# Gate and q/k products in 128x32 tiles, stages reordered, and the layer norm's small steps moved between engines

## The diff under test

- q/k: instead of one product with a 128x128 weight tile over 512 columns, eight products with 128x32 weight tiles over 128 columns, each group of 32 output partitions holding one pair of token tiles. They land in `za` instead of `zb`. ScalarE takes them out with six instructions (four for q on 32 partitions x 128, two for k on 128x128, with a scale column that is 1 or 0) instead of three over 512 columns. The biases come as columns that VectorE makes by a transposition at the start.
- Gate: instead of four products with the tokens as 128x128 weights and 16 columns of `gate2`, four with `gate2` as a 128x32 weight tile over 128 columns of tokens. A VectorE transposition (`gate_turned`) brings the logits back to tokens by partition.
- Layer norm: the mean (sum times 1/64) goes from VectorE to GpSimd; the variance step on VectorE is dropped, its 1/64 goes into ScalarE's Square as a scale of 1/8, and epsilon is a 65th column that the sum of squares takes in.
- Order: the gate product stands before hidden products 2 and 3 on TensorE; the first norm's transposition stands behind the values' product `o_product`, in stage 1 instead of 2, and its copy on ScalarE stands between Gelu 2 and Gelu 3 instead of after Gelu 5. The second `y_transpose` uses `zb` and follows the first one, and VectorE adds both outputs ahead of `weighted(c, 1)`.

```diff
@@ scalar: copy of q and k, square
-                nc.scalar.activation(sq[n][:, :, :], xc[n][:, :, :], ACT.Square).then_inc(sq_ready[n], 1)
+                nc.scalar.activation(sq[n][:, :, 0:CH], xc[n][:, :, :], ACT.Square, scale=1.0 / ROOT_CH).then_inc(sq_ready[n], 1)
...
-                nc.scalar.activation(q_t[0:WIDTH + QK, :, :], zb[0:WIDTH + QK, :], ACT.Identity,
-                                     bias=bqk[0:WIDTH + QK, :])
+                for j in range(PAIRS_T):
+                    rows = slice(j * WIDTH, (j + 1) * WIDTH)
+                    nc.scalar.activation(q_t[rows, j, :], bank[rows, 0:P], ACT.Identity, bias=bias_cols[rows, 0, 0:1])
                 for half in range(2):
-                    at, frm = half * WIDTH, (2 + half) * WIDTH
-                    last = nc.scalar.activation(k_t[half][at:at + QK, :, :], zb[frm:frm + QK, :], ACT.Identity,
-                                                bias=bqk[frm:frm + QK, :])
+                    last = nc.scalar.activation(k_t[half][:, :], bank[:, P:2 * P], ACT.Identity,
+                                                bias=bias_cols[:, 1 + half, 0:1], scale=bias_cols[:, 3 + half, 0:1])
@@ scalar: body
                 if c.exists():
                     hidden(c, 2)
+                if a.exists():
+                    first_norm_copied(a)
+                if c.exists():
                     hidden(c, 3)
                 if s.exists():
                     score_exp(s)
...
                     hidden(c, 5)
-                if a.exists():
-                    first_norm_copied(a)
@@ gpsimd: center, inverse_root
+                wait(pool, sums_ready[n], img.m + 1)
+                pool.tensor_tensor(mean[n][:, :], s_sum[n][:, :], one_over_ch[:, :], ALU.mult).then_inc(ln_mean[n], 1)
...
-                pool.tensor_tensor(rstd[n][:, :], var[n][:, :], minus_half[:, :], ALU.pow).then_inc(rstd_ready[n], 1)
+                pool.tensor_tensor(rstd[n][:, :], s_sq[n][:, :], minus_half[:, :], ALU.pow).then_inc(rstd_ready[n], 1)
@@ vector: gate, body (after)
+            def gate_turned(img):
+                wait(dve, gate_done, img.m + 1)
+                wait(dve, route_step, ROUTE_STEPS * (img.m - 1) + 1)
+                nc.vector.transpose(lg_rows[:, :, :].rearrange("p f c -> p (f c)"), zb[:, 0:P]).then_inc(lg_turned, 1)
...
+                if z.exists():
+                    norm_squares(1, z)
+                if b.exists():
+                    second_choice(b)
+                    both_choices(b)
...
+                if y.exists() and not is_last(y):
+                    output_first(y, 0)
+                if y.exists() and not is_last(y):
+                    output_first(y, 1)
+                if y.exists() and not is_last(y):
+                    output_second(y, 0)
+                if y.exists() and not is_last(y):
+                    output_second(y, 1)
+                if c.exists():
+                    weighted(c, 1)
@@ tensor: products
-                mm(zb[:, :], wqk[:, :], xt[:, :, :]).then_inc(qk_done, 1)
+                for n in range(2):
+                    for j in range(PAIRS_T):
+                        last = mm(bank[j * WIDTH:(j + 1) * WIDTH, n * P:(n + 1) * P], wqk[:, n, :], xt[:, j, :])
+                last.then_inc(qk_done, 1)
...
-                for j in range(PAIRS_T):
-                    last = mm(zb[:, j * 2 * EXPERTS:(j + 1) * 2 * EXPERTS], x2t[img.par][:, j * P:(j + 1) * P],
-                              gate2[:, :])
+                tokens = x2t[img.par][:, :].rearrange("p (j q) -> p j q", q=P)
+                for r in range(QUADS):
+                    rows = slice(r * WIDTH, (r + 1) * WIDTH)
+                    last = mm(zb[rows, 0:P], gate2[:, :], tokens[:, :, rows])
@@ tensor: body
                     score_product(s)
+                if b.exists():
+                    gate_product(b)
...
-                if b.exists():
-                    gate_product(b)
                 if z.exists():
                     if s.exists():
                         wait(pe, soft_shifted, s.m + 1)
                     o_product(z)
+                if a.exists():
+                    wait(pe, lg_turned, b.m + 1)
+                    first_norm_transposed(a)
                 if c.exists():
                     pair_product(c, 0)
...
-                if a.exists():
-                    wait(pe, route_step, ROUTE_STEPS * b.m + 1)
-                    first_norm_transposed(a)
...
-                    wait(pe, gy_added, ADDS * (y.m + 1) - 1)
+                    wait(pe, gy_added, ADDS * (y.m + 1))
...
                     y_transpose(y, 0)
+                    if a.exists():
+                        wait(pe, xt_ready, a.m + 1)
+                    elif b.exists():
+                        wait(pe, lg_turned, b.m + 1)
+                    y_transpose(y, 1)
```

More of the change, by code:

```diff
@@ L38 @@
 ROUTE_STEPS, SOFT_STEPS = 15, 2
+BIAS_COLS = 5
+ROOT_CH = 8.0
 KEEP_START = 18
@@ L110, in metaformer_kernel @@
         ident = sb("ident", [P, P])
-        wqk = sb("wqk", [P, P])
-        bqk = sb("bqk", [P, 1])
+        wqk = sb("wqk", [P, 2, WIDTH])
+        bias_rows = sb("bias_rows", [P, BIAS_COLS, WIDTH])
+        bias_cols = sb("bias_cols", [P, BIAS_COLS, WIDTH])
         wv2 = sb("wv2", [P, 2, CH])
         bv_all = sb("bv_all", [P, CH])
-        gate2 = sb("gate2", [P, 2 * EXPERTS])
+        gate2 = sb("gate2", [P, WIDTH])
         gb_all = sb("gb_all", [P, EXPERTS])
@@ L121, in metaformer_kernel @@
         minus_half = sb("minus_half", [P, TILES])
+        one_over_ch = sb("one_over_ch", [P, TILES])
         rank = sb("rank", [P, EXPERTS])
@@ L127, in metaformer_kernel @@
         xc = [sb(f"xc{n}", [P, TILES, CH]) for n in (1, 2)]
-        sq = [sb(f"sq{n}", [P, TILES, CH]) for n in (1, 2)]
+        sq = [sb(f"sq{n}", [P, TILES, CH + 1]) for n in (1, 2)]
         s_sum = [sb(f"s_sum{n}", [P, TILES]) for n in (1, 2)]
@@ L131, in metaformer_kernel @@
         s_sq = [sb(f"s_sq{n}", [P, TILES]) for n in (1, 2)]
-        var = [sb(f"var{n}", [P, TILES]) for n in (1, 2)]
         rstd = [sb(f"rstd{n}", [P, TILES]) for n in (1, 2)]
@@ L137, in metaformer_kernel @@
         q_t = sb("q_t", [P, PAIRS_T, P])
-        k_t = [sb(f"k_t{n}", [P, PAIRS_T, P]) for n in range(2)]
+        k_t = [sb(f"k_t{n}", [P, P]) for n in range(2)]
         sc_max = sb("sc_max", [P, TILES])
@@ L147, in metaformer_kernel @@
         x2t = [sb(f"x2t{n}", [P, PAIRS_T * P]) for n in range(2)]
+        lg_rows = sb("lg_rows", [P, PAIRS_T, WIDTH])
         lg1 = sb("lg1", [P, TILES, EXPERTS])
@@ L186, in metaformer_kernel @@
         sqs_ready = [sem(f"sqs_ready{n}") for n in (1, 2)]
-        ln_var = [sem(f"ln_var{n}") for n in (1, 2)]
         rstd_ready = [sem(f"rstd_ready{n}") for n in (1, 2)]
@@ L197, in metaformer_kernel @@
         x2_done, x2t_ready = sem("x2_done"), sem("x2t_ready")
-        gate_done, route_step, gate_exp = sem("gate_done"), sem("route_step"), sem("gate_exp")
+        gate_done, lg_turned, route_step, gate_exp = sem("gate_done"), sem("lg_turned"), sem("route_step"), sem("gate_exp")
+        bias_placed, bias_ready = sem("bias_placed"), sem("bias_ready")
         cw_ready, cwt_ready = sem("cw_ready"), sem("cwt_ready")
@@ L205, in metaformer_kernel @@
         fold_ready, tail_weighted, tail_added = sem("fold_ready"), sem("tail_weighted"), sem("tail_added")
-        W_DMAS, GATE_DMAS, EARLY_DMAS, PLACED_DMAS = 5, 3, 1, 10
-        CONSTANTS = 1 + EXPERTS + 1 + 4
-        ZEROED = 5
+        W_DMAS, GATE_DMAS, EARLY_DMAS, PLACED_DMAS, BIAS_DMAS = 5, 3, 1, 6, 3
+        CONSTANTS = 1 + EXPERTS + 1 + 2 + 3
+        ZEROED = 7
         CW_STORES = 16 * QUADS
@@ L223, in _ @@
             for half in range(2):
-                rows = slice(half * CH, (half + 1) * CH)
[L225 to L229, removed]
+                rows, at = slice(half * CH, (half + 1) * CH), slice(half * QK, (half + 1) * QK)
+                sp.dma_start(wqk[rows, 0, at], wq).then_inc(w_placed, 16)
+                sp.dma_start(wqk[rows, 1, at], wk).then_inc(w_placed, 16)
+                sp.dma_start(bias_rows[:, 1 + half, at], bk.unsqueeze(0).to_broadcast([P, QK])).then_inc(bias_placed, 16)
+            sp.dma_start(bias_rows[:, 0, 0:2 * QK].rearrange("p (h c) -> p h c", h=2),
+                         bq.unsqueeze(0).unsqueeze(0).to_broadcast([P, 2, QK])).then_inc(bias_placed, 16)
+            for half in range(2):
+                rows = slice(half * CH, (half + 1) * CH)
                 sp.dma_start(wv2[rows, half, :], wv).then_inc(w_placed, 16)
@@ L282, in _ @@
         def _(pool):
-            pool.memset(wqk[:, :], 0.0).then_inc(zeroed, 1)
+            pool.memset(wqk[:, :, :], 0.0).then_inc(zeroed, 1)
             pool.memset(wv2[:, :, :], 0.0).then_inc(zeroed, 1)
-            pool.memset(bqk[:, :], 0.0).then_inc(zeroed, 1)
+            pool.memset(bias_rows[:, :, :], 0.0).then_inc(zeroed, 1)
             pool.memset(gate2[:, :], 0.0).then_inc(zeroed, 1)
@@ L289, in _ @@
```

(155 more changed lines are left out.)

24 lines of the change are left out of this document (3 added, 21 removed).

## The computation

```python
def _ln(v, eps):                       # over the 64 channels
    m, s = mean(v, -1), var(v, -1)
    return (v - m) / sqrt(s + eps)
# attention inside each image row of 32 pixels
y = _ln(x, 1e-6)
q, k, v = y @ Wq + bq, y @ Wk + bk, y @ Wv + bv      # 64 -> 8, 8, 64
x = x + softmax(einsum('bhwd,bhvd->bhwv', q, k)) @ v
# mixture of experts, 8 experts, the two largest gates
t = _ln(x, 1e-5)
probs = softmax(t @ gate_w + gate_b)                 # 64 -> 8
cw = probs kept at its top 2, zero elsewhere
out = x + sum_e cw[:, e] * (gelu(t @ W1[e] + b1[e]) @ W2[e] + b2[e])   # 64 -> 128 -> 64
```

## Where the time went without the edit

| what | value |
|---|---|
| median of 3 executions | 392.69 us (390.7 to 394.89) |
| profiled execution, its own time | 394.45 us |
| span of its trace | 392.7 us |
| TensorE busy | 373.6 us, 95% |
| VectorE busy | 305.9 us, 78% |
| ScalarE busy | 258.2 us, 66% |
| GpSimd busy | 264.5 us, 67% |
| share of the chain that ended last: TensorE | 82% |
| Gelu out of `ps_h`, L436 | x128, 1110 ns each |
| hidden product, L938, `ps_h` | x512 instructions, 616 ns each |
| pair product, L938, `ps_y` | x504 instructions, 608 ns each |
| q and k out of `zb`, L453 | 8x512, x32, 681 ns each |
| `rstd` (power -0.5) on GpSimd, L313 | x32, 1645 ns each |

### Profiler output for the unedited kernel

The page is one execution under the profiler, slowest core; times in us unless marked ns, Lnnn a source line. Parts: engine busy times, 40 slices in busy tenths (PEclk is TensorE's granted clock), DMA queues, the critical chain, the costliest instruction groups (busy, mean ns, idle before and its releaser), DMA issues.

```text
span 392.7 us, 9064 instructions
## 1 busy us (share of the span) xinstructions
PE 373.6 (95%) x2984; PEld 182.5 (46%) x2984; DVE 305.9 (78%) x691; ACT 258.2 (66%) x320; POOL 264.5 (67%) x242
## 2 busy tenths in 40 slices
PE   5778898899999999999999999999999999999996
PEld 5567443434445353534444443545344454433334
DVE  2358969997888979797898979797998779676644
ACT  1435869646877767676778767676768775657450
POOL 5757368678687688868687778778586645572541
PEclk9989999999999999999999999999999999999999
DMA  4991062173709173553709091644618091829382
GB/s 110 167 220 27 0 152 67 48 172 84 163 5 219 26 177 65 124 120 89 155 7 234 8 204 37 139 106 106 141 48 198 5 213 34 195 53 232 74 177 53
DMA packets 43947, 43.69 MB, mean 111 GB/s; under 512 B 31633, under 2 KB 35729, under 8 KB 43921
## 3 DMA queue, kind: packets, MB, share of 16 engines
q1 hardware_dynamic: 42736, 43.06, 49.4%
q10 hardware_dynamic: 1184, 0.30, 0.3%
HBM read 38.62 MB, written 4.72 MB: 110 GB/s over the span
## 4 chain that ended last, share of the span: by engine, by line
PE 82%; DVE 7%; issue 4%; POOL 4%; DMA 1%; ACT 1%; DVEq 0%; POOLq 0%; ACTq 0%
PE ps_h L938 29%; PE ps_y L938 29%; PE za L938 10%; PE zb L938 7%; PE za L990 4%; PE zb L1029 2%; PE zb L996 2%; POOL rstd L313 2%; DMA resid<-in_x 1%; DVE probs_t L713 1%; POOL xc L306 1%; DVE xn L719 1%; POOL resid L318 1%; DVE gy L774 1%; DVE s_sum L567 1%
## 5 line engine op out<-in xcount | busy, mean ns | idle before, releaser
L436 ACT ACTIVATE h<-ps_h,b_col 128x1024 f32<-128x1024 f32 x128 | 138.2, 1110 | 95.8 <-PE ps_h L938 95.7
L352 POOL TENSOR_TENSOR acc<-acc,gy 128x512 f32<-128x512 f32 x93 | 116.8, 1278 | 47.6 <-DVE gy L774 47.6
L938 PE MATMUL ps_h<-x2t,w_sb 64*128 64x512 f32 x512 | 128.0, 616 | 0.6 <-ACT h L436 0.6
L938 PE MATMUL ps_y<-h,w_sb 128*64 128x512 f32 x504 | 122.9, 608 | 2.0 <-DVE gy L774 1.1
L774 DVE SCALAR_TENSOR_TENSOR gy<-ps_y,b_col,cw_all 128x1024 f32<-128x1024 f32 x47 | 60.1, 1279 | 25.2 <-PE ps_y L938 22.7
L938 PEld LDWEIGHTS ps_h<-x2t,w_sb 64*128 64x128 f32 x512 | 43.8, 186 | 72.9 <-issue 66.1
L313 POOL TENSOR_TENSOR rstd<-var,minus_half 128x8 f32<-128x8 f32 x32 | 52.6, 1645 | 31.4 <-DVE var L583 31.3
L938 PEld LDWEIGHTS ps_y<-h,w_sb 128*64 128x64 f32 x504 | 31.9, 137 | 49.0 <-issue 44.4
L306 POOL TENSOR_TENSOR xc<-resid,mean 128x512 f32<-128x512 f32 x32 | 32.9, 1042 | 30.3 <-issue 15.3
L713 DVE STREAM_TRANSPOSE probs_t<-probs 32x256 f32<-32x256 f32 x64 | 27.8, 434 | 0.7
L567 DVE TENSOR_REDUCE s_sum<-resid 128x8 f32<-128x512 f32 (+1 forms) x32 | 21.7, 679 | 8.2 <-DMA resid<-in_x 7.9
(11 more groups left out here) (83 smaller groups left out, 483.1 us busy)
## 6 DMA issues: line engine op xcount, KB each, us to landing
cw_all<-cw_rows SPq DMA_DIRECT2D x128, 256.0 KB, 5.7
out<-resid SPq DMA_DIRECT2D x15, 256.0 KB, 6.9
cw_rows<-cw_t SPq DMA_DIRECT2D x64, 8.0 KB, 1.4
w_sb<-in_L_ffn_W SPq DMA_DIRECT2D x3, 256.0 KB, 5.2
resid<-in_x SPq DMA_DIRECT2D x1, 512.0 KB, 4.8
resid<-in_x SPq DMA_DIRECT2D x1, 256.0 KB, 4.3
resid<-in_x ACTq DMA_DIRECT2D x1, 256.0 KB, 4.8
out<-resid SPq DMA_DIRECT2D x2, 128.0 KB, 2.0
```

The source lines that it names most:

```text
L352: pool.tensor_tensor(acc[img.par][:, at], acc[img.par][:, at], gy[:, pair % 2, at], ALU.add)\
L436: nc.scalar.activation(h[:, slot, :], ps_h[:, slot % 2, :], ACT.Gelu, bias=b1_col[:, e:e + 1])\
L938: return nc.tensor.matmul(*args, start=True, stop=True)
```

## Forecast, written ahead of the run

The prediction took TensorE to bound the steady state, with the new order's loop at about 21.9 us per image; gains of about 2 us each from full passes, last passes and pipeline filling gave 387 us, range 375 to 397.

## Measured

The kernel now needs 0.63% less time.

| | before | after |
|---|---|---|
| median of 20 executions | 393.44 us (390.7 to 397.15) | 390.44 us (388.61 to 391.91) |
| ratio to before, 95% interval | | 0.9937 (0.9917 to 0.9957) |
| profiled execution, its own time | 394.45 us | 390.75 us |
| span of its trace | 392.7 us | 389.0 us |

The account below looks back on a forecast made before the run.

Parts of the forecast that it names:

- TensorE sets the steady state: Steady state, 200 to 225 us: the chain of waits is TensorE alone, one image every 21.8 us.
- the tiles take about 1.15 us off its work: Gate and q/k on TensorE: 128x32 tiles alone take about 1.15 us off an image, some 13 us over eleven full passes.
- The order gives the saving back through ScalarE: Full pass: the copy ahead of Gelu 3 delays it 2.2 us, then square and weighting; loop about 21.9 us, like the old image.
- The sum: Whole kernel: gains of about 2 us each from full passes, last passes and filling the pipeline, giving 387 us.
- the last ones: Last passes, without the copy: gain 0.6 us each, about 2 us.
- filling the pipeline: Start of the kernel: about 2 us gained from fewer constants, shorter q/k and fewer layer norm steps.
- full passes gain only 0 to 0.5 us each, say 2 us in all: Eleven full passes: the new loop is as long as the old image, so only this small gain remains.
- The way to slower: Full-pass loop: waits between engines add 0.1 us each, so an image takes 22.4 us and the time is 397.5 us.
- A slack loop: Full-pass loop: slacker than summed, so TensorE stays the bound and the time is near 376 us.

## Afterwards

### Why the loop came out as predicted and the gain did not

**Main cause of the outcome.** The 128x32 tiles took about 1 us of TensorE's work off each image (15 us of busy time over the span), and the new order took it back in every full pass: a pass took 21.81 us before and 21.87 us after. TensorE now stands 1.0 us in each pass, 0.88 us of it for VectorE ahead of pair product 2, the third of the four products that go one after the other into the single bank `ps_y`. What holds it is a loop. ScalarE's copy of the first norm's transposition was put between Gelu 2 and Gelu 3 of the eight Gelus of a pass, so ScalarE stood 1.26 us for the transposition; both exponentials, Gelu 4 and the square came later; and VectorE stood 0.62 us for the square ahead of its sum of squares, the output additions and the weighting that frees the bank. Moving that one copy behind the exponentials, and nothing else, gave 382.5 us for 390.4 and 21.20 us per pass.

**TensorE sets the steady state, and the tiles take about 1.15 us off its work.** The durations held roughly (gate estimated at 0.35 us, 0.41 in the timeline and 0.26 on the chain; q/k estimated at 0.55, measured 0.64). What the prediction drew from them, that the tiles alone would save some 13 us, failed. With the old order, and the tiles and the layer norm's moves kept, the kernel took 394.0 us, as long as before, because VectorE was close behind: the new gate gave it a transposition of 0.32 us and turned a bias addition of 0.22 us into one of 1.27. With the gate's old form put back in that kernel it took 388.3 us, faster by 5.7 with more work for TensorE.

**The order gives the saving back through ScalarE.** This held in every link but one. Counted from the start of pair product 2 in the pass before (198.08 us in the trace of before, 196.47 in that of the change), the prediction had the first norm's transposition end after 11.7 us, Gelu 3 begin after 12.3, the square end after 18.1 and the next pair product 2 begin after 21.8; measured were 11.6, 12.1, 18.0 and 21.8. The one that was off did not change the sum: VectorE was to reach its sum of squares 1.6 us ahead of the square and had only 0.62 to spare. The new order alone, with the old products, took 400.8 us, 22.68 us per pass: 0.87 us more per pass, which the tiles had to pay back first.

**The sum.** The prediction put 2 us of gain on the full passes, 2 on the last ones and 2 on filling the pipeline, 387 us in all. Measured in the spans, the last passes gained 2.2 us and the fill with the first pass 1.9, but the ten full passes between lost 0.4. The failed term is "full passes gain only 0 to 0.5 us each, say 2 us in all". The loop as summed ended at 219.9 us, where the old pass ended at 219.94, so it left no gain, and the prediction added one that nothing carried. That is 2.4 us of the miss; with the medians the gain was 3.0 us where 5.7 was forecast. The 390.4 us lay inside the stated range of 375 to 397, and a change of 0.6% in the outcome "within 1%", which had a chance of 0.30 against 0.53 for a larger gain.

**The strongest ways out.** The way to slower, waits between engines of 0.1 us each and 22.4 us per pass, did not come. Its time of 397.5 us was also mis-added: 392.7 us before, plus 0.6 us over eleven passes, less the 4 us of the fill and the last passes, is 395.3. A slack loop with 376 us did not come either. Even with the copy moved, 0.41 us of waiting for VectorE stayed in a pass.

**A second limit behind the first.** Taking VectorE's sum of squares behind the weighting also cut the loop, and brought only 386.2 us where 381.5 was expected: GpSimd then stood 3.62 us for the sum and the first norm came late to TensorE, 8.4 us of waits over the run.

### What to carry to other kernels

When work is taken off a busy engine, follow the next few engines for one full pass around the loop and compare its length with the pass, link by link, before counting the saving: here the loop left none. An instruction moved ahead in a strictly ordered list delays everything behind it until its input comes, so place it where its input is already there. And when a product's new layout needs one more step on another engine, count that step with what it reads: in the old order the gate's new form saved 0.6 us on TensorE and cost 1.4 on VectorE.

### What the runs showed of the hardware that was not expected

VectorE instructions on 128x64 elements with both inputs in SBUF ended just behind GpSimd's running instruction, and the profile books the wait as their own duration. VectorE and then GpSimd in the changed kernel, timelines of the same stretch:

```profile
205.86 0.69 DVE L616 TENSOR_TENSOR lg<-lg_rows,gb_all 128x64 f32<-128x64 f32 x1
206.58 0.22 DVE L623 TENSOR_REDUCE lg_max<-lg 128x8 f32<-128x64 f32 x1
206.84 0.94 DVE L627 TENSOR_TENSOR lg<-lg,lg_max 128x64 f32<-128x64 f32 x1
207.81 1.20 DVE L632 SCALAR_TENSOR_TENSOR top_ranks<-lg,rank 128x64 f32<-128x64 f32 x1
```

```profile
205.43 1.04 POOL L333 TENSOR_TENSOR xn<-xc,rstd 128x512 f32<-128x512 f32 x1
206.43 2.51 POOL L360 TENSOR_TENSOR acc<-acc,gy 128x512 f32<-128x512 f32 x2
```

The bias addition (L616) ends at 206.55 us, just behind GpSimd's 206.47, and L632 ends at 209.01, just behind 208.94; the reduction between them, with one input, keeps its 0.22 us. The same two take 0.23 us when GpSimd is idle (at 55.55 and 56.32 us in this trace), and the bias addition that read PSUM in the kernel before kept 0.23 us beside a running GpSimd (at 208.91 us). The Trainium skill, "SBUF — State Buffer", section "Who interferes with whom", says that a VectorE instruction with two SBUF inputs contends with a GpSimd instruction that reads SBUF, that one with at most one SBUF input, outside the two-port modes, does not, and that the shared port pair is an exclusive lock. The traces agree: the bias addition took 0.69 us in the changed kernel and 1269 ns on average with the old order, against 224 ns where it read PSUM.

TensorE's granted clock fell twice in either trace, always within the first 82 us and between the levels of 2.4 and 1.2 GHz: to a mean of 0.66 from 25 to 30 us and 0.72 from 76 to 82 us before, and to 0.68 from 20 to 25 us and 0.66 from 47 to 52 us after. It followed waits of TensorE of 1.93 and 1.10 us before, and 1.66 and 2.34 us after. At the later fall the two products behind the wait took 1.49 and 3.24 us for 1.14 and 1.94 before, 1.82 and 2.95 for 1.09 and 1.94 after, about 1.7 us more each time. Both kernels have two such falls of about that size, so they do not bear on the difference.
